# Second chunk of a fused attention and ternary FFN kernel: rounding passes and top-k in a new order, down 0 in the order of the signs, the scaling of the reciprocals on GpSimd

## The edit

On VectorE, the second chunk has at most one rounding pass behind each of most blocks, top-k steps stand one or two blocks earlier, and passes 18 and 19 move behind the blocks, on either side of the last `replace`. ScalarE's signs follow. `TERN_ORDER` has pieces 7 and 15 earlier. TensorE's down 0 takes blocks 0 to 3, 8 to 15 and 4 to 7, and waits for each piece of the down weights instead of for all. In chunks 0 and 1 the factor 2^11 (`PS`) is no longer brought in on VectorE, by scaling the sums ahead of the reciprocal, but on GpSimd, by a multiply of the 16 reciprocals of a row ahead of `normalise`; its place in GpSimd's stream is behind the wait for the low half of the tile before and ahead of the wait for the selected values.

```diff
--- before.py
+++ after.py
@@ -147,7 +147,7 @@
         d4 = sb("d4", [P, 2, H, TOPK])
         s4 = sb("s4", [P, 2, H])
         r4 = sb("r4", [P, 2, H])
-        s4p = sb("s4p", [P, 2, H])
+        r4p = sb("r4p", [P, 2, H])
         bqs = sb("bqs", [P, KD])
         bvs = sb("bvs", [P, KD])
         mx = sb("mx", [P, 8])
@@ -220,7 +220,7 @@
         asum_done, tot_ready, tota_ready, tern_step = (sem(n) for n in ("asum_done", "tot_ready", "tota_ready", "tern_step"))
         tern_scale, own_asum = sem("tern_scale"), sem("own_asum")
         rounded, tern_ready = sem("rounded"), sem("tern_ready")
-        sum_scaled = sem("sum_scaled")
+        recip_scaled = sem("recip_scaled")
 
         qa_done, qa32_ready, qa_hi, qa_lo = sem("qa_done"), sem("qa32_ready"), sem("qa_hi"), sem("qa_lo")
         va_done, va32_ready, va_hi, va_lo = sem("va_done"), sem("va32_ready"), sem("va_hi"), sem("va_lo")
@@ -264,7 +264,7 @@
 
         ASUM_DVE = (0, 1)
         ASUM_ACT = (16, 17, 18, 19) + tuple(range(2, 16)) + tuple(range(20, 24))
-        TERN_ORDER = (0, 8, 1, 9, 4, 12, 2, 10, 5, 13, 3, 11, 6, 14, 22, 23, 16, 17, 7, 15, 20, 21, 18, 19)
+        TERN_ORDER = (0, 8, 1, 9, 4, 12, 2, 10, 5, 13, 3, 11, 6, 14, 7, 15, 22, 23, 16, 17, 20, 21, 18, 19)
 
         def after_tern(*pieces):
 
@@ -673,18 +673,20 @@
                 def down(t, of=range(NE)):
 
                     wait(pe, h32_ready, j, NE, NE - 1 if t < 2 else NE)
-                    if kind == "second" and t == 0:
-                        pe.wait_ge(tern_ready, len(TERN_ORDER))
                     if kind == "last" and t >= 2:
 
                         wait(pe, y_ready, i, TT, t - 1)
+                    late = kind == "second" and t == 0
+                    first, final = of[0] == 0, of[-1] == (7 if late else NE - 1)
                     for e in of:
+                        if late and e % 2 == 0:
+                            pe.wait_ge(tern_ready, after_tern(2 * NPIECE + e // 2))
                         if t == 0:
                             wait(pe, h_lo, j, NE, e + 1)
                         for a in range(2):
                             last = pe.matmul(down_bank(kind, t), hT[:, a, e, t * P:(t + 1) * P], td[:, e, :],
-                                             start=(e == 0 and a == 0), stop=(e == NE - 1 and a == 1))
-                    if NE - 1 in of:
+                                             start=(first and e == of[0] and a == 0), stop=(final and e == of[-1] and a == 1))
+                    if final:
                         last.then_inc(dn_done, 1)
 
                 if kind == "first":
@@ -733,7 +735,7 @@
                 if att:
                     v(0)
                     v(1)
-                    down(0)
+                    down(0, (*range(4), *range(8, NE), *range(4, 8)) if kind == "second" else range(NE))
                     down(1, range(NE if nxt else NE // 2))
                     v(2)
                     v(3)
@@ -1052,12 +1054,12 @@
                     sign(4)
                     sign(12)
                 late = kind == "second"
-                SIGN_AT = {0: (2,), 1: (10,), 2: (5, 13), 3: (3, 11), 4: (6,), 5: (14,), 8: (22, 23), 9: (16, 17), 11: (7, 15), 12: (20, 21), 14: (18,)}
+                SIGN_AT = {0: (2,), 1: (10,), 2: (5, 13), 3: (3, 11), 4: (6,), 5: (14,), 6: (7, 15), 8: (22,), 9: (23,), 10: (16,), 11: (17,), 12: (20,), 13: (21,)}
                 SUM_AT = {2: (4,), 3: (5,), 4: (6, 7)}
-                exp4_at = (4, 9, 13) if late else (3, 6, 11, 15)
+                exp4_at = (4, 7, 12) if late else (3, 6, 11, 15)
                 exps_at = (6, 10, 15) if late else (5, 9, 13)
-                probs_at = (9, 14) if late else (7, 11, 15)
-                logits_at = (9, 14) if late else (7, 11)
+                probs_at = (9, 13) if late else (7, 11, 15)
+                logits_at = (9, 13) if late else (7, 11)
                 for e in range(NE):
                     if ffn:
                         tanh(e)
@@ -1086,9 +1088,10 @@
                 if ffn:
                     hidden_hi(NE - 1)
                 if late:
+                    exp4(3)
+                    sign(18)
+                    probs_hi(2)
                     sign(19)
-                    probs_hi(2)
-                    exp4(3)
                 if att:
                     exps(3)
                     probs_hi(3)
@@ -1181,11 +1184,16 @@
 
                 def normalise(t):
                     wait(pool, recip_ready, i, TT, t + 1)
+                    wait(pool, p_lo, i, TT, t)
+                    factor = r4[:, t % 2, :]
+                    if kind in POOL_LO:
+
+                        factor = r4p[:, t % 2, :]
+                        pool.tensor_scalar(factor, r4[:, t % 2, :], PS, None, ALU.mult).then_inc(recip_scaled, 1)
+                        wait(pool, recip_scaled, i, TT, t + 1)
                     wait(pool, p_raw, i, TT, t + 1)
-
-                    wait(pool, p_lo, i, TT, t)
                     pool.tensor_tensor(Pb.rearrange("p (h l) -> p h l", h=H), Lb[:, t % 2, :, 0:NL],
-                                       r4[:, t % 2, :].rearrange("p (h a) -> p h a", a=1).broadcast_to([P, H, NL]),
+                                       factor.rearrange("p (h a) -> p h a", a=1).broadcast_to([P, H, NL]),
                                        ALU.mult).then_inc(p_ready, 1)
 
                 def hidden_lo(e):
@@ -1262,14 +1270,14 @@
                     low_q(m)
                 late = kind == "second"
                 shift_at = (4, 8, 13) if late else (2, 6, 10, 14)
-                normalise_at = (7, 12) if late else (4, 8, 12)
+                normalise_at = (7, 11) if late else (4, 8, 12)
                 for e in range(NE):
                     if ffn:
                         hidden_lo(e)
                     if not att:
                         continue
-                    if late and e in (9, 14):
-                        probs_lo((9, 14).index(e))
+                    if late and e in (9, 13):
+                        probs_lo((9, 13).index(e))
                     if e in shift_at:
                         shift(shift_at.index(e))
                     if e in normalise_at:
@@ -1505,13 +1513,7 @@
                     wait(dve, sum_ready, i, TT, t + 1)
 
                     wait(dve, p_ready, i, TT, t - 1)
-                    total = s4[:, t % 2, :]
-                    if kind in POOL_LO:
-
-                        total = s4p[:, t % 2, :]
-                        dve.tensor_scalar(total, s4[:, t % 2, :], 1.0 / PS, None, ALU.mult).then_inc(sum_scaled, 1)
-                        wait(dve, sum_scaled, i, TT, t + 1)
-                    dve.reciprocal(r4[:, t % 2, :], total).then_inc(recip_ready, 1)
+                    dve.reciprocal(r4[:, t % 2, :], s4[:, t % 2, :]).then_inc(recip_ready, 1)
 
                 def select(t):
                     wait(dve, e_ready, i, TT, t + 1)
@@ -1710,13 +1712,14 @@
                     return
                 late = kind == "second"
                 if late:
-                    AFTER = {0: [(round_to, 3), (round_to, 11)], 1: [(round_to, 6), (round_to, 14)], 2: [(maxes, 0, 0), (maxes, 0, 1)],
-                             3: [(slots, 0), (replace, 0, 0)], 4: [(replace, 0, 1), (sums, 0)], 5: [(tern_total, 2), (maxes, 1, 0)],
-                             6: [(maxes, 1, 1), (slots, 1), (select, 0)], 7: [(tern_scale_of, 2), (ffn_scales,), (round_to, 22), (round_to, 23)],
-                             8: [(round_to, 16), (round_to, 17), (replace, 1, 0)], 9: [(replace, 1, 1), (sums, 1)],
-                             10: [(round_to, 7), (round_to, 15), (round_to, 20)], 11: [(round_to, 21), (maxes, 2, 0)],
-                             12: [(maxes, 2, 1), (slots, 2), (select, 1)], 13: [(replace, 2, 0), (round_to, 18)],
-                             14: [(replace, 2, 1), (sums, 2)], 15: [(round_to, 19), (maxes, 3, 0)]}
+                    AFTER = {0: [(round_to, 3)], 1: [(round_to, 11)], 2: [(round_to, 6), (maxes, 0, 0), (maxes, 0, 1)],
+                             3: [(round_to, 14), (slots, 0), (replace, 0, 0)], 4: [(round_to, 7), (replace, 0, 1), (sums, 0)],
+                             5: [(round_to, 15), (tern_total, 2), (maxes, 1, 0)], 6: [(maxes, 1, 1), (slots, 1), (select, 0)],
+                             7: [(tern_scale_of, 2), (round_to, 22), (ffn_scales,), (replace, 1, 0)],
+                             8: [(round_to, 23), (replace, 1, 1), (sums, 1)], 9: [(round_to, 16)],
+                             10: [(round_to, 17), (select, 1), (maxes, 2, 0)], 11: [(round_to, 20), (maxes, 2, 1), (slots, 2)],
+                             12: [(round_to, 21), (replace, 2, 0)], 13: [(replace, 2, 1), (sums, 2)],
+                             14: [(maxes, 3, 0)], 15: [(maxes, 3, 1), (slots, 3), (select, 2)]}
                 else:
                     AFTER = {0: [], 1: [(maxes, 0, 0), (maxes, 0, 1)],
                          2: [(slots, 0), (replace, 0, 0)], 3: [(replace, 0, 1), (sums, 0)],
```

(5 more changed lines are left out.)

## What the kernel has to compute

```python
x = L0_attn_hidden_states                       # (2, 2048, 512)
# attention on layernorm(x): 16 heads of 32, 64 latent keys
attn_logits = einsum('bhtd,lhd->bhtl', Q, latent) / sqrt(HD)
topk_logits, topk_idx = top_k(attn_logits, 4)
attn_weights = softmax(topk_logits)
attn_output = (weighted sum of the 4 latents + V) @ Wo.T + bo
x = x + layernorm(attn_output)
# FFN on layernorm(x), all three weights ternary: scale = mean|W| + 1e-8,
# W = clip(round(W / scale), -1, 1) * scale
hidden = silu(x @ wu.T) * (x @ wg.T)            # 2048 wide
x = x + layernorm(hidden @ wd.T)
```

## Where the time went without the edit

| | us |
|---|---|
| median of 3 runs | 1043.37 (1043.03 to 1043.6) |
| profiled execution, span | 1041.1 |
| TensorE busy | 966.8 (93%) |
| VectorE busy | 740.6 (71%) |
| GpSimd busy | 539.9 (52%) |
| ScalarE busy | 514.7 (49%) |
| VectorE busy in 145 to 185 us | 39.3 of 40 |
| TensorE busy in 145 to 185 us | 34.2 of 40 |

### Its profile

The page is one execution under the profiler, slowest core; times in us unless marked ns, Lnnn a source line. Parts: engine busy times, 40 slices in busy tenths (PEclk is TensorE's granted clock), DMA queues, the critical chain, the costliest instruction groups (busy, mean ns, idle before and its releaser), DMA issues.

```text
span 1041.1 us, 17874 instructions
## 1 busy us (share of the span) xinstructions
PE 966.8 (93%) x5738; PEld 471.0 (45%) x5738; DVE 740.6 (71%) x2672; ACT 514.7 (49%) x803; POOL 539.9 (52%) x444
## 2 busy tenths in 40 slices
PE   2474998899999999999999999999999999999997
PEld 2332544345444454445444454445444454445443
DVE  7996899746994768836895669936896569845433
ACT  4867987245454455345453455354553454423430
POOL 2466446664565446654566445654465646643330
PEclk9786999999999999999999999999999999999999
DMA  8944502433014321253023431244022321212001
GB/s 260 400 94 92 163 1 61 113 90 101 16 28 101 73 72 20 41 116 96 10 41 71 90 82 20 41 101 112 10 41 61 89 43 21 41 41 62 0 1 41
DMA packets 149334, 76.94 MB, mean 74 GB/s; under 512 B 135824, under 2 KB 135824, under 8 KB 148112
## 3 DMA queue, kind: packets, MB, share of 16 engines
q1 hardware_dynamic: 149264, 76.18, 29.1%
HBM read 34.21 MB, written 8.39 MB: 41 GB/s over the span
## 4 chain that ended last, share of the span: by engine, by line
PE 76%; DVE 10%; ACT 4%; issue 4%; POOL 2%; DMA 2%; SPq 0%; DVEq 0%; ACTq 0%; POOLq 0%
PE ug L668 36%; PE ug L685 17%; PE ring L534 12%; PE ring L646 7%; PE ring L582 2%; DVE Lr L1498 2%; PE ug L534 1%; DMA PT<-halves 1%; DVE v L1476 1%; PE ring L626 1%; DVE ugt L1461 1%; ACT TU L847 1%; DVE stx L1612 1%; DMA x_in<-in_x 1%; DVE halves L1456 1%
## 5 line engine op out<-in xcount | busy, mean ns | idle before, releaser
L668 PE MATMUL ug<-X1T,TU 128*128 128x512 f16 (+1 forms) x1152 | 245.1, 356 | 8.0 <-DVE ugt L1466 6.2
L1193 POOL TENSOR_TENSOR hT<-ugt,hT 128x512 f16<-128x512 f32 x128 | 168.2, 1314 | 162.2 <-ACT hT L962 162.2
L668 PE MATMUL ug<-X1T,TG 128*128 128x512 f16 (+1 forms) x1152 | 244.8, 355 | 0.0
L685 PE MATMUL ug<-TD,hT 128*128 128x512 f16 x960 | 212.4, 381 | 3.2 <-issue 3.2
L949 ACT ACTIVATE ugt<-ug,cu 128x512 f32<-128x512 f32 x128 | 87.9, 687 | 200.8 <-PE ug L668 200.0
L668 PEld LDWEIGHTS ug<-X1T,TU 128*128 128x128 f16 x1152 | 110.3, 98 | 117.2 <-issue 5.7
L668 PEld LDWEIGHTS ug<-X1T,TG 128*128 128x128 f16 x1152 | 112.7, 98 | 108.6
L1461 DVE SCALAR_TENSOR_TENSOR ugt<-ugt,ug 128x512 f32<-128x512 f32 x128 | 87.4, 683 | 98.6 <-ACT ugt L949 97.6
L685 PEld LDWEIGHTS ug<-TD,hT 128*128 128x128 f16 x960 | 93.7, 98 | 119.3 <-issue 8.9
L1498 DVE MATCH_REPLACE8 Lr<-v,Lb 128x68 f32<-128x68 f32 x512 | 102.4, 212 | 0.2 <-issue 0.2
L1531 DVE BATCH_NORM_STATS2 stf<-ug 128x6 f32<-128x512 f32 x30 | 20.8, 694 | 102.9 <-PE ug L685 102.9
(11 more groups left out here) (195 smaller groups left out, 1464.9 us busy)
## 6 DMA issues: line engine op xcount, KB each, us to landing
out_dram<-Lr SPq DMA_DIRECT2D x32, 256.0 KB, 3.1
x_in<-in_x SPq DMA_DIRECT2D x7, 1024.0 KB, 5.5
x<-in_x SPq DMA_DIRECT2D x28, 256.0 KB, 3.3
PT<-in_Wd SPq DMA_DIRECT2D x8, 512.0 KB, 7.2
hT<-in_Wu SPq DMA_DIRECT2D x4, 512.0 KB, 9.7
hT<-in_Wg SPq DMA_DIRECT2D x4, 512.0 KB, 15.2
x_in<-in_Wd SPq DMA_DIRECT2D x4, 512.0 KB, 5.6
x_in<-in_x SPq DMA_DIRECT2D x4, 256.0 KB, 4.1
```

Source lines behind the costliest of these rows:

```text
L668: last = pe.matmul(ug[:, 2 * (e % 2) + s, cols], w[:, k, e * P:(e + 1) * P], X1T[:, b, k, cols], start=(k == 0 and b == 0), stop=(k == KD ...
L685: last = pe.matmul(down_bank(kind, t), hT[:, a, e, t * P:(t + 1) * P], td[:, e, :], start=(e == 0 and a == 0), stop=(e == NE - 1 and a == 1))
L1193: pool.tensor_tensor(hT[:, 1, e, :], ugt[:, 2 + e % 2, :], hT[:, 0, e, :], ALU.subtract).then_inc(h_lo, 1)
```

## Timing with the edit

The edit hardly moved the run time (-0.27%).

| | before | after |
|---|---|---|
| median, us | 1043.48 (6 runs, 1042.02 to 1043.84) | 1039.88 (6 runs, 1039.03 to 1041.66) |
| profiled execution, span, us | 1041.1 | 1039.3 |
| VectorE busy, us | 740.6 | 734.1 |
| GpSimd busy, us | 539.9 | 544.3 |
| last replace of chunk 1 ends, us | 191.3 | 187.1 |

The kernel is 3.6 us faster: ratio 0.9973, 95% interval 0.9964 to 0.9983, which is a gain of 1.8 to 3.8 us.

The account below looks back on a forecast made before the run. VectorE was taken to bound the second chunk through the last top-k's end: 8 us less 2 for the load of x, net 6, plus 1.5 in chunk 0, together 7.5; forecast 1036 us, between 1031 and 1041.

Parts of the forecast that it names:

- 6 us were for the second chunk: Chunk 1: 8 us from an earlier end of the last top-k, less 2 us for the load of x; net 6 us.
- 1.5 for chunk 0: Chunk 0: TensorE's 11.7 us wait before its second half of weighing hangs on the top-k chain with some scalings; gain 1.5 us.
- 8 us for how much earlier the last top-k would end: VectorE, second chunk: work removed from ahead of the last top-k's end was taken to move that end 8 us.
- three scalings of the sums: VectorE, ahead of the last top-k's end: 1.9 us each for 16 columns beside GpSimd, 5.7 us removed.
- the second pass of a pair: VectorE: a pair takes 3.8 us, single undisturbed passes 0.75 each; separating them saves about 2.3 us once, less elsewhere.
- pass 19: VectorE, second chunk: put behind the last top-k's end, so it no longer delays that end; no separate size given.
- the gain is what that end moves: Second chunk: the last top-k's end sets when TensorE meets the last transpose of probabilities, 17.4 us before weighing.
- The load of x: Next chunk's 1 MB load, issued just ahead of the third transpose of probabilities, estimated to cost that chain 2 us.
- GpSimd's multiply: GpSimd: the small multiply falls into its wait for the selected values and costs nothing.
- TensorE's waits ahead had room: Second chunk: TensorE's 8.1 us of waits ahead of the last transpose allow the 8 us gain.
- down 0 covered the late passes: TensorE, second chunk: down 0 in the order of signs covers passes 18 and 19; no separate size given.

## Review

### Why the prediction was half right

The direction was right and the size was double: 7.4 us forecast, 3.6 measured. In its sum 6 us were for the second chunk and 1.5 for chunk 0; the traces show 3.6 and nothing. **The main cause of the gain is that the last top-k of the second chunk ends 4.2 us earlier (187.1 against 191.3 us), which brings the last transpose of the probabilities and with it weighing 3.6 us forward (205.1 against 208.7).** Between the two ends, three things changed. The last low half began 1.1 us later than its data allowed, as in GpSimd's stream it stands behind the reciprocal square root of the next chunk's layernorm, taken as a power ("the power" below). GpSimd's `shift` took 2.4 us against 1.9. And the last transpose took 4.3 us against 5.2, which gave 0.9 us back that nobody had forecast and that the earlier end doesn't explain; what sets its length, no run shows.

The scaling moved alone made the kernel 1.4 us faster, the new orders (with down 0 in the order of the signs) 2.4, each within about 1 us. With the scaling alone, counted from the start of the chunk's third up/gate block, the top-k ended 2.1 us earlier and the shorter last transpose (4.3 us) gave another 0.9 at weighing. The order of down 0 has no gain of its own: alone it made the kernel 1.1 us slower, with 7.0 us of waiting ahead of weighing. It is what lets passes 18 and 19 go last: with the rest of the change and down 0 as it was, the kernel took 0.8 us more than before.

- **The step that failed: the prediction took 8 us for how much earlier the last top-k would end, made up of three scalings of the sums, the second pass of a pair, and pass 19.** That end moved 4.2.
  - The scalings were sized at three times 1.9 us from one row, and that row is the fourth tile's, which stands behind the end. The three ahead of it, in the kernel before:

```profile
137.60 0.18 DVE L1512 TENSOR_SCALAR s4p<-s 128x16 f32<-128x16 f32 x1
...
157.79 1.89 DVE L1512 TENSOR_SCALAR s4p<-s 128x16 f32<-128x16 f32 x1
...
178.99 1.89 DVE L1512 TENSOR_SCALAR s4p<-s 128x16 f32<-128x16 f32 x1
```

  - So tile 0's took 0.18 us and those of tiles 1 and 2 took 1.89: 3.4 us above their undisturbed length stood ahead of that end, not 5.7. The 128x16 instruction is long only beside GpSimd, and each one has to be looked up.
  - The passes were sized by what a pair lost beside GpSimd. Taken apart, most ran in 0.73 to 1.03 us, but one took 1.55, and pass 18, put between the two last replaces, lost its time beside `normalise` (2.15 us) and the `select` of tile 1 beside the low half (2.85 against 1.21). GpSimd's long instructions are as many as before, and another instruction of VectorE now meets them. VectorE was busy 70.0 us between 111 and 187 us, against 69.8 before: it did more in that stretch, not the same in less.
- **The strongest point against "the gain is what that end moves".** With pass 18 behind the last replace the top-k ended another 1.6 us earlier (185.5) and weighing began 1.2 us later (206.4). Sign 19 was 0.8 us later and the load of x behind it took 0.45 us longer. So most of the 8 us would probably not have come through either: in the changed kernel, after about 4 us, the path through the load of x had taken over.
- **The load of x: its cost was put in the wrong place.** It was forecast to slow the third transpose by 2 us, an estimate with no row behind it. In the changed kernel that transpose was issued 2.8 us behind the load and took 4.3 us as before. With pass 18 behind the last replace it was issued 1.0 us behind the load and took 6.6 us: there a cost of the forecast size appeared, so the load also limits what an earlier end can bring. What the load holds up in the changed kernel are the statistics of the next chunk, the power that waits for them, and the last low half that stands behind the power. That costs 1.0 us at weighing: with the low half put ahead of the power, weighing began at 204.1 us, but the kernel's time didn't fall (1041.3 us, 1.5 under its before), since a second chain through the transposes of x ended no earlier.
- **Chunk 0: 1.5 us forecast, nothing arrived.** In the changed kernel its second half of weighing starts at 89.7 us against 89.3. Two of its four scalings were long (1.73 and 1.87 us). Where the first stood, VectorE now waits 2.57 us for the exponential in place of 0.81; where the second stood, `select` took 2.05 us in place of 1.16. The last low half was done 0.5 us earlier, but the transpose behind it took 5.3 us against 4.4. It took 5.3 in all five kernels with the scaling on GpSimd and 4.4 in all three with it on VectorE; by what way, no run shows.
- **GpSimd's multiply cost the chain nothing, but not for the reason forecast.** It was said to fall into GpSimd's wait for the selected values. In the second chunk these were there already when the multiply of tiles 0 to 2 began (tile 2: `select` ended at 181.6 us, the multiply began at 182.7), so its 0.25 us stood ahead of `normalise`; the last tile's took 1.03 us and ended 0.1 us behind its `select`. It cost nothing because the last `normalise` was done at 194.8 us and the high half that reads it could begin only at 196.2, behind the third transpose.
- **Right:** TensorE's waits ahead had room, and down 0 covered the late passes but for 1.2 us.

On the two engines holding each other up: the Trainium skill, page "SBUF — State Buffer", section "Who interferes with whom", says that VectorE's `tensor_scalar` can take a mode that needs the port pair it shares with GpSimd, that a VectorE instruction with two inputs in SBUF contends with GpSimd's reads, and that the later one blocks until the other is done. The traces agree: the 128x16 scaling took 0.17 to 0.18 us undisturbed and 1.89 beside GpSimd, `select` (two inputs) 1.22 and 2.85. The reciprocal, at 0.25 us, was not longer beside GpSimd.

### What to carry to other kernels

When an instruction is long only because another engine is at work, taking it away frees less than its length: first look up each occurrence, then ask which instruction will meet the other engine next. When a chain is shortened, walk back from its end again, in each engine's order, and look for the next releaser: here a load and a layernorm of the next chunk stood ahead of the last low half, and took over after 4 us. Read the lengths of the transfers on the chain again as well: one transpose gave 0.9 us that no edit aimed at. And an earlier start on TensorE is worth nothing if the data of a later step is the limit; it may cost, since the wait moves and the clock can fall behind it.

### What the runs showed of the hardware

- A 7.0 us wait ahead of weighing went with a granted clock of 0.77 in 205 to 220 us (1.00 before) and matmuls of 1.05 us against 0.63 for the same 16. A 7.6 us wait ahead of down 0 went with a granted clock of 0.79 in the next 10 us, first at the level of 1.2 GHz (0.50 in 190 to 194 us) and then at 2.4 (1.00 in 196 to 200 us): 64 matmuls took 16.3 us where the same 64 took 13.98 at full clock.
- So a wait can cost more than its length, but doesn't always. With the scaling alone TensorE waited 3.5 us ahead of weighing and down 2 took 7.1 us at full clock. With pass 18 behind the last replace it waited 3.5 us too, and down 2 took 8.4. In the kernel before, 3.2 us ahead of down 0 went with a granted clock of 0.67 in 185 to 190 us and 15.7 us for the 64 matmuls, which cost nothing, since TensorE still waited 2.0 us ahead of weighing. What tells them apart, no run shows.
- A VectorE instruction on 16 columns took ten times its length beside GpSimd (1.89 us against 0.18).
- The same transpose of the probabilities took 4.3 to 5.2 us as the last of chunk 1, and 6.6 us as the third where the 1 MB load of x had been issued 1.0 us ahead of it.
- The granted clock in the chain of chunk 0 is not the same from execution to execution. In four kernels whose chunk 0 is the same (the changed one, and the changed one with down 0 as before, with the low half ahead of the power, with pass 18 behind the last replace) it was 1.00, 0.63, 1.00 and 0.58 in 101 to 105 us, and chunk 1 started up to 1.4 us apart. Single traces are compared from a common point behind it.
